# Layer 0 with 192 channels held as 128 and 64, and double C products with seven B products on GpSimd in the scan

## The edit

In layer 0 the tiles that feed q, k, v and the two MLP products hold channels 0 to 127 on 128 partitions, and channels 128 to 191 twice, on partitions 0 to 63 and 64 to 127. A product over channels is then one matmul of 128 rows and one of 64; the 64-row matmuls of two result tiles stand next to each other, one in the lower and one in the upper rows. In the second MLP product the last 64 output channels go to the lower and upper 64 partitions of one bank, for the first and the last four windows. PSUM banks are dealt out anew: q and k get four, v two, the first MLP product four. The normalized values are copied once more for the second set of 64 channels, and the result is stored by four transfers in place of one. In the scan a C product covers two steps, and GpSimd makes the B product in seven steps of a part, VectorE in 17.

```diff
-        xhat = sb("xhat", [PT, 2, NPAIR, C])
-        xnT = sb("xnT", [HC, 2, UW, WP])
+        xhat = sb("xhat", [PT, 2, NPAIR, 256])
+        xnT = sb("xnT", [128, 2, UW, WP])
...
+        part = lambda f: slice(WP * f, WP * f + WP)
+        cut = lambda f: slice(UH * f, UH * f + UH)
+        gate = lambda m: (6, 7, 4, 5, 6, 7)[m]
...
             def store(u, par):
-                dst = xn[:, :, bass.ds(u * UT + SHIFT * IMG, UT)].rearrange("a p t -> p a t")
-                sp.dma_start(dst, x1T[:, par]).then_inc(x1_out[par], 16)
+                dst = xrow[:, bass.ds(u * UT + SHIFT * IMG, UT)]
+                sp.dma_start(dst[0:128], x1T[:, par]).then_inc(x1_out[par], 16)
+                low = dst[128:C].rearrange("p (i c) -> p i c", i=WS)
+                lows = x1L[:, par].rearrange("p (i c) -> p i c", i=WS)
+                mid, end = IMG // 2, IMG // 2 - SHIFT
+                sp.dma_start(low[:, :, SHIFT:SHIFT + mid], lows[0:64]).then_inc(x1_out[par], 16)
+                sp.dma_start(low[:, :, SHIFT + mid:IMG], lows[64:128, :, 0:end]).then_inc(x1_out[par], 16)
+                sp.dma_start(low[:, :, 0:SHIFT], lows[64:128, :, end:mid]).then_inc(x1_out[par], 16)
...
-                ins.then_inc(ln_dve[which], 1)
+                ins.then_inc(hat_done[which], 1)
+                hold(dve, hat_done[which], u + 1, fence)
+                nc.vector.tensor_copy(xhat[:, which, :, C:256], xhat[:, which, :, 128:C]).then_inc(ln_dve[which], 1)
...
+                for m in range(0, MC, 2):
+                    if m == 0:
                         pe.wait_ge(x2_done, 2 * u + 2)
+                        if attn_u is not None:
+                            pe.wait_ge(qk_evac, 4 * attn_u + 4)
+                    elif m == 4:
+                        pe.wait_ge(gelu_done, MC * u + 2)
+                    w = lambda f: slice(128 * (m + f), 128 * (m + f) + 128)
+                    for f in range(2):
+                        pe.matmul(ps[:, gate(m + f), 0:UT], w1_sb[:, 0, w(f)], h2T[:, 0, :], start=True, stop=False)
+                    for f in range(2):
+                        mm = pe.matmul(ps[:, gate(m + f), 0:UT], w1_sb[part(f), 1, w(f)], h2T[part(f), 1, :],
+                                       start=False, stop=True)
+                    mm.then_inc(h_full, 1)
...
+                    if a == 0:
+                        pe.matmul(ps[:, 6, 0:UT], w2_sb[:, m, 0:128], g_sb[:, m, :], start=(m == 0), stop=False)
                     else:
+                        for f in range(2):
+                            pe.matmul(ps[part(f), 7, 0:UH], w2_sb[:, m, 128:C], g_sb[:, m, cut(f)], start=(m == 0), stop=False)
...
+                for e in (0, 2):
+                    for f in range(2):
+                        if e and not first:
+                            pe.wait_ge(x2_done, 2 * u - 1 + f)
+                        pe.matmul(ps[0:HC, 4 + e + f, 0:UT], wqkv_sb[:, 0, HC * (e + f):HC * (e + f) + HC], xnT[:, 0, :, 0:WT],
+                                  start=True, stop=False)
+                    for f in range(2):
+                        mm = pe.matmul(ps[0:HC, 4 + e + f, 0:UT], wqkv_sb[part(f), 1, HC * (e + f):HC * (e + f) + HC],
+                                       xnT[part(f), 1, :, 0:WT], start=False, stop=True)
                     mm.then_inc(qk_full, 1)
...
                 pair_scores(u, 0)
+                if not first:
+                    pe.wait_ge(gelu_done, MC * (u - 1) + 4)
                 pair_scores(u, 1)
...
-POOL_PAIRS = (3, 7)
-DVE_PAIRS = tuple(p for p in range(NPR) if p not in POOL_PAIRS)
+POOL_PAIRS = (3, 5, 7)
+POOL_STEPS = (3, 7, 11, 13, 15, 19, 23)
+DVE_STEPS = tuple(s for s in range(3 * NPR) if s not in POOL_STEPS)
...
-                    for s in range(STEPS):
+                    for s in range(0, STEPS, 2):
                         n = STEPS * v + s
-                        pool.wait_ge(scan_done, n + 1)
-                        after(pool, red_done, n - RP + 1)
-                        nc.gpsimd.tensor_tensor(pr[:, s % RP, :], hs[:, s % RH, :], c_u[:, d, s % NPR, :],
-                                                ALU.mult).then_inc(prod_done, 1)
-                        if s % 4 == 1:
-                            i = s // 4 + 1
-                            if i < len(POOL_STEPS):
-                                times_b(b, w, i)
-                            elif w + 1 < WI:
+                        pool.wait_ge(scan_done, n + 2)
+                        after(pool, red_done, n - RP + 2)
+                        nc.gpsimd.tensor_tensor(pr[:, s % RP:s % RP + 2, :], hs[:, s % RH:s % RH + 2, :],
+                                                c_u[:, d, s % NPR:s % NPR + 2, :], ALU.mult).then_inc(prod_done, 2)
+                        if s + 7 in POOL_STEPS:
+                            times_b(b, w, POOL_STEPS.index(s + 7))
+                        elif s + 7 - STEPS == POOL_STEPS[0]:
+                            if w + 1 < WI:
                                 times_b(b, w + 1, 0)
```

More of the change, by code:

```diff
@@ L32 @@
 NPAIR = UW // 2
+HW = UW // 2
+UH = UT // 2
 HID = 4 * C
@@ L53, in build_layer0 @@
 def build_layer0(nc, io, xn, n_units):
-    x_win, w_qkv, w_proj, w1, w2, cols0, b1c, pb, ident = io
+    x_win, w_qkv, w_proj, w1, w2, cols0, cols1, b1c, pb, ident = io
+    xrow = xn.rearrange("a p t -> (a p) t")
     with ExitStack() as ctx:
@@ L58, in build_layer0 @@
         ps = ctx.enter_context(nc.psum_tensor("a_psum", [128, 8, 512], F32))
-        wqkv_sb = sb("wqkv_sb", [HC, 2, 3 * C])
+        wqkv_sb = sb("wqkv_sb", [128, 2, 3 * C])
         wp_sb = sb("wp_sb", [HC, 2, C])
-        w1_sb = sb("w1_sb", [HC, 2, HID])
+        w1_sb = sb("w1_sb", [128, 2, HID])
         w2_sb = sb("w2_sb", [128, MC, C])
-        cols = sb("cols", [HC, 16])
+        cols = sb("cols", [HC, 6])
+        colw = sb("colw", [128, 10])
         b1_sb = sb("b1_sb", [128, MC])
@@ L85, in build_layer0 @@
         x2 = sb("x2", [PT, NPAIR, C])
-        h2T = sb("h2T", [HC, 2, UT])
+        h2T = sb("h2T", [128, 2, UT])
         g_sb = sb("g_sb", [128, MC, UT])
-        x1T = sb("x1T", [HC, 2, 2, UT])
+        x1T = sb("x1T", [128, 2, UT])
+        x1L = sb("x1L", [128, 2, UH])
         scores = lambda q: ps[:, 3 * (q % 2):3 * (q % 2) + 3, 0:2 * WT].rearrange("p r (a k) -> p r a k", a=2)
         score_rows = lambda q, w, r, hh: ps[WP * w:WP * w + WT, 3 * (q % 2) + r, WT * hh:WT * hh + WT]
-        LN1W, LN1B, QKB, VB, LN2W, LN2B, B2 = 0, 2, 4, 8, 10, 12, 14
+        QKB, VB = 0, 4
+        LN1W, LN1B, LN2W, LN2B, B2 = 0, 2, 4, 6, 8
+        part = lambda f: slice(WP * f, WP * f + WP)
+        cut = lambda f: slice(UH * f, UH * f + UH)
+        gate = lambda m: (6, 7, 4, 5, 6, 7)[m]
         w_in = sem("a_w_in")
@@ L102, in build_layer0 @@
         ln_act = [sem("a_ln1_act"), sem("a_ln2_act")]
+        hat_done = [sem("a_hat1"), sem("a_hat2")]
         t1_done, t2_done = sem("a_t1_done"), sem("a_t2_done")
@@ L129, in _ @@
         def _(sp):
-            for dst, src in ((wqkv_sb[:], w_qkv.rearrange("(a p) n -> p a n", a=2)),
-                             (wp_sb[:], w_proj.rearrange("(a p) n -> p a n", a=2)),
-                             (w1_sb[:], w1.rearrange("(a p) n -> p a n", a=2)),
+            for tile, w in ((wqkv_sb, w_qkv), (w1_sb, w1)):
+                sp.dma_start(tile[:, 0, :], w[0:128]).then_inc(w_in, 16)
+                sp.dma_start(tile[0:64, 1, :], w[128:C]).then_inc(w_in, 16)
+                sp.dma_start(tile[64:128, 1, :], w[128:C]).then_inc(w_in, 16)
+            for dst, src in ((wp_sb[:], w_proj.rearrange("(a p) n -> p a n", a=2)),
                              (w2_sb[:], w2.rearrange("(a p) n -> p a n", a=MC)),
-                             (cols[:], cols0), (b1_sb[:], b1c), (id_sb[:], ident),
+                             (cols[:], cols0), (colw[:], cols1), (b1_sb[:], b1c), (id_sb[:], ident),
                              (pb_sb[:], pb.unsqueeze(0).to_broadcast([PT, C]))):
@@ L142, in store @@
             def store(u, par):
-                dst = xn[:, :, bass.ds(u * UT + SHIFT * IMG, UT)].rearrange("a p t -> p a t")
-                sp.dma_start(dst, x1T[:, par]).then_inc(x1_out[par], 16)
-            sp.sem_inc(x1_out[0], 16)
-            sp.sem_inc(x1_out[1], 16)
+                dst = xrow[:, bass.ds(u * UT + SHIFT * IMG, UT)]
[6 more added lines that the diff above has]
+                sp.dma_start(low[:, :, 0:SHIFT], lows[64:128, :, end:mid]).then_inc(x1_out[par], 16)
+            sp.sem_inc(x1_out[0], 64)
+            sp.sem_inc(x1_out[1], 64)
             load(0, 0)
@@ L163, in last @@
                 store(u - 1, 1 - par)
-                sp.wait_ge(x1_out[0], 16 * half + 16)
-                sp.wait_ge(x1_out[1], 16 * half + 16)
+                sp.wait_ge(x1_out[0], 64 * half + 64)
+                sp.wait_ge(x1_out[1], 64 * half + 64)
             units(sp, step, last)
@@ L170, in _ @@
         def _(pool):
-            pool.wait_ge(w_in, 16 * 8)
+            pool.wait_ge(w_in, 16 * 13)
```

(113 more changed lines are left out.)

## The program it belongs to

```python
# layer 0, on x of (16, 56, 56, 192): shifted windows of 7x7, 6 heads of 32 channels
xn = layernorm(x, ln1_w, ln1_b)
q, k, v = (windows(roll(xn, -3)) @ qkv_w + qkv_b)       # 192 -> 3 * 192
o = softmax(q @ k.T * 32 ** -0.5) @ v
x = x + roll(windows_back(o @ proj_w + proj_b), 3)
h = gelu(layernorm(x, ln2_w, ln2_b) @ mlp_w1 + mlp_b1)   # 192 -> 768
x = x + h @ mlp_w2 + mlp_b2                              # 768 -> 192
# layer 1, four directions of 3136 tokens, 16 states n for each of 192 channels d
x_dbl = einsum('bkdl,kcd->bkcl', cross_scan(x), x_proj_weight)
dts, Bs, Cs = split(x_dbl, [12, 28])
dts = softplus(dts @ dt_projs_weight + dt_projs_bias)
h_t = exp(dt_t * A) * h_prev + (dt_t * x_t) * B_t        # the scan, per d and n
y_t = sum_n h_t * C_t
out = layernorm(cross_merge(y + Ds * x), ln_weight, ln_bias)
```

## Baseline

| | us |
|---|---|
| median of 3 runs | 22967.06 |
| lowest, highest | 22964.62, 22971.02 |
| the profiled execution's own time | 22945.61 |
| its span in the profile | 22943.7 |

### One profiled run, no edit

The page is one execution under the profiler, slowest core; times in us unless marked ns, Lnnn a source line. Parts: engine busy times, 40 slices in busy tenths (PEclk is TensorE's granted clock), DMA queues, the critical chain, the costliest instruction groups (busy, mean ns, idle before and its releaser), DMA issues. The chain is left out here.

```text
span 22943.7 us, 293200 instructions
## 1 busy us (share of the span) xinstructions
PE 17647.8 (77%) x83608; PEld 6309.6 (28%) x83608; DVE 19727.5 (86%) x21620; ACT 9704.4 (42%) x14887; POOL 16120.9 (70%) x8708
## 2 busy tenths in 40 slices
PE   8999999999997777777777777777777777777731
PEld 5555555653221111111111111111111111111111
DVE  5555555457998999999999999999999999999976
ACT  3333333335775444444444444444444444444420
POOL 0000000004666999999999999999999999999977
PEclk9999999999898677667766777677677767777665
DMA  0000000004666555555555555555555555555566
GB/s 18 15 15 15 15 14 15 15 15 149 228 228 190 118 119 120 119 118 119 120 120 118 119 120 120 118 119 120 120 118 119 120 119 118 119 120 119 118 142 165
DMA packets 926428, 2417.73 MB, mean 105 GB/s; under 512 B 69222, under 2 KB 278632, under 8 KB 909872
## 3 DMA queue, kind: packets, MB, share of 16 engines
q1 hardware_dynamic: 925232, 2404.98, 46.2%
HBM read 1897.33 MB, written 507.38 MB: 105 GB/s over the span
## 5 line engine op out<-in xcount | busy, mean ns | idle before, releaser
L1175 POOL TENSOR_TENSOR c_pr<-c_hs,c_c_u 128x784 f32<-128x784 f32 x6144 | 11225.8, 1850 | 754.4 <-DVE c_hs L1139 752.9
L1082 ACT ACTIVATE c_psum<-c_dt_u,c_a_neg 128x784 f32<-128x784 f32 x6144 | 5641.7, 918 | 8509.9 <-DVE c_hs L1139 8467.0
L1027 PE MATMUL c_psum<-c_pr,c_red 128*64 128x392 f32 x24576 | 7518.7, 729 | 0.8 <-POOL c_pr L1175 0.8
L1016 PE MATMUL c_psum<-c_br_u,c_sel 48*128 48x512 bf16 (+1 forms) x9216 | 3209.3, 441 | 3987.6 <-DVE c_dbx L1119 3891.5
L1139 DVE TENSOR_TENSOR_SCAN c_hs<-c_psum,c_carry,c_dbx 128x784 f32<-128x784 f32 x3456 | 6260.4, 1840 | 0.0
L1119 DVE TENSOR_TENSOR c_dbx<-c_u_u,c_psum 128x784 f32<-128x784 f32 x4608 | 4367.8, 948 | 50.3 <-PE c_psum L1016 50.3
L177 POOL TENSOR_TENSOR a_xpb<-a_x_sb,a_pb_sb 98x768 f32<-98x768 f32 x128 | 231.1, 1805 | 5050.3 <-DVE a_x L262 5038.3
L1016 PEld LDWEIGHTS c_psum<-c_br_u,c_sel 48*128 48x128 bf16 x9216 | 557.1, 102 | 8483.8 <-DVE c_dbx L1119 7964.9
L1164 POOL TENSOR_TENSOR c_dbp<-c_u_u,c_bp_u 128x784 f32<-128x784 f32 x1536 | 2851.9, 1857 | 40.9 <-DMA c_c_u<-scr_bc 40.9
L1027 PEld LDWEIGHTS c_psum<-c_pr,c_red 128*64 128x64 f32 x24576 | 1808.2, 181 | 3530.2 <-issue 2298.6
L1139 DVE TENSOR_TENSOR_SCAN c_hs<-c_psum,c_carry,c_dbp 128x784 f32<-128x784 f32 x1152 | 2127.1, 1846 | 0.0
(11 more groups left out here) (105 smaller groups left out, 18134.1 us busy)
## 6 DMA issues: line engine op xcount, KB each, us to landing
c_c_u<-scr_bc SPq DMA_DIRECT2D x512, 1568.0 KB, 26.9
c_dt_u<-scr_dt SPq DMA_DIRECT2D x512, 588.0 KB, 7.4
c_u_u<-scr_u SPq DMA_DIRECT2D x512, 588.0 KB, 10.7
c_bp_u<-scr_bc SPq DMA_DIRECT2D x512, 392.0 KB, 20.3
scr_dt<-p_dt_o SPq DMA_DIRECT2D x384, 392.0 KB, 2.7
scr_u<-p_u_o SPq DMA_DIRECT2D x384, 392.0 KB, 2.4
scr_y<-c_y_sb SPq DMA_DIRECT2D x256, 294.0 KB, 14.4
d_yin<-scr_y SPq DMA_DIRECT2D x32, 2352.0 KB, 14.6
```

Source lines behind the costliest of these rows:

```text
L1016: mm = pe.matmul(b_ps[:, n0:n1], sel[:, s % NPR, :], br_u[:, d, n0:n1], start=True, stop=True)
L1027: mm = pe.matmul(Y(3 * w + q)[64 * h:64 * h + 64, :], red[:], pr[:, s % RP, HT * h:HT * h + HT], start=(p == 0 and opens(w)), stop=(p == N ...
L1082: nc.scalar.activation(dA(s), dt_u[:, d, s // NPR, :], ACT.Exp, scale=a_neg[:, k, s:s + 1]).then_inc(exp_done, 1)
L1175: nc.gpsimd.tensor_tensor(pr[:, s % RP, :], hs[:, s % RH, :], c_u[:, d, s % NPR, :], ALU.mult).then_inc(prod_done, 1)
```

## Expected

TensorE was taken to bound layer 0 and VectorE the scan, with GpSimd nearly full. 22967 less 540 (layer 0) and 205 (scan) gave 22222, said as 22220 us, range 22000 to 22480.

## Measured

Faster: a run takes 2.9% less time than it did.

The changed kernel takes 22310.02 us (median of 4 runs, 22294.96 to 22319.57) against 22966.44 (median of 4 runs): a ratio of 0.9713, 95% interval 0.9696 to 0.9730, 656 us less.

What follows compares the result with a forecast made beforehand.

Steps and rivals of the forecast that it cites:

- That pairs overlap: Layer 0: the new 64-row matmul pairs run side by side, as two 64-column scan matmuls do in 0.88 us together.
- The size of layer 0: Layer 0: matmul slots removed save near 6 us a unit, 4.2 us after waits; over 128 units 540 us.
- The scan's pair on which the prediction leaned: Scan: two 64-column matmuls of 392 columns side by side take 0.88 us together, little more than one alone.
- That waits would eat part of it: Layer 0: TensorE waits for second layer norm and ScalarE's affine, VectorE limits attention; near 6 us becomes 4.2 a unit.
- The scan, predicted 205 us: Scan: one B product less on VectorE per part, 0.86 us each over 256 parts, 220 us, taken as 205.
- The discount of 15 us for a nearly full GpSimd: Scan: GpSimd's 31 products make 56.7 us a part, nearly full, so 205 us is taken instead of 220.
- The other side: Layer 0 pairs don't overlap, copy and store cost 190 us; GpSimd limits the scan, +150: about 23300 us; slower 0.04.
- A double C product, feared at over 3.8 us: Scan, slower case: a double product over 3.8 us makes GpSimd the limit, adding 150 us.

## Afterwards

### Why the direction was right and layer 0's share too large

The kernel became 656 us faster, 22966 to 22310, where the prediction had 745 (540 in layer 0, 205 in the scan), for two causes that don't touch each other. In layer 0, 415 us, mainly because the 64-row matmuls of two result tiles overlap when one reads the lower and one the upper rows. In the scan, 224 us, because one B product in each of 256 parts left VectorE, which is that stage's limit. Edits of the one stage left the other's time within 5 us.

Where a unit of layer 0 spends TensorE's time, from start to start of its matmuls, as means of the units in which the clock was full throughout (71, 50 and 2 of them), in us:

| | before | changed | changed, but both matmuls of each pair on the same rows |
|---|---|---|---|
| q and k | 5.51 | 4.64 | 5.87 |
| v | 3.17 | 2.74 | 3.31 |
| first MLP product | 8.07 | 7.11 | 9.08 |
| second MLP product | 8.58 | 6.86 | 6.86 |
| waits | 2.85 | 3.24 | 2.46 |
| all else | 12.45 | 12.60 | 12.60 |
| unit | 40.62 | 37.18 | 40.17 |

- **That pairs overlap: right, and the main cause.** With both matmuls of each pair in q, k, v and the first MLP product put on the same rows, and nothing else changed, a pair went from 0.86 to 1.51 us and the kernel to 22873 us: 563 us slower. So 3.0 of the 3.4 us that a unit gained at full clock are the overlap. What remains is a balance of larger terms: the second MLP product, whose packing that run left alone, fell by 1.71 us, and 1.16 us of waits for copies out of the PSUM banks of q, k and v are gone; against that the 128-row and 64-row matmuls, when they don't overlap, take 1.50 us more than the 96-row ones, and TensorE waits longer in the attention part. No run took these terms apart. For the second MLP product the trace suggests overlap too: four 64-column matmuls of 196 columns take 0.80 us, where two 128-row matmuls of 392 columns take 1.50.
- **The size of layer 0, predicted 540 us and measured 415: the step that failed.** The sum took away whole matmul slots (3 of 12 in each MLP product, 2 of 8 in q and k, a quarter of v), near 6 us a unit, and priced what was left at a slot each. The matmuls of these products shrank by only 4.0 us. TensorE loses about 0.2 us each time it goes over between 128-row and 64-row matmuls: a single pair takes 0.86 us and, with the order changed so that two pairs stand in a row, the two take 1.52, so a pair alone is 0.66 and the passage 0.2; two 128-row matmuls take 1.50 us and four in a row 2.83, so the passage the other way costs 0.17. The first MLP product has six such passages and fell from 8.07 to 7.11 us, where nine slots of 0.67 make 6.0. The scan's pair on which the prediction leaned stood already at 0.88 us beside 0.68 for one matmul in layer 0, and the sum left that difference out. The Trainium skill, page "TensorEngine Tiling (Array Packing)", section "Key Properties", states "Changing tiling mode (not just tile) drains the TensorE". By that rule 64-row pairs pay at both ends, and the trace agrees, with about 0.2 us at each.
- **That waits would eat part of it: right in kind, far too large in size.** The prediction gave back about 1.8 of its 6 us. New waits did come: after q and k TensorE waited about 0.3 us for the second layer norm, which has the new copy, after v 0.46 us for ScalarE's affine, ahead of the second MLP product 0.4 us for a gelu; VectorE waited 0.58 us in the softmax for ScalarE's first exponential, which stands behind the gelus and a table load. But before the change TensorE had waited 0.85 us in q and k for ScalarE's copies out of their banks and 0.31 us for VectorE's copies of v; with more banks these waits are gone. Together its waits grew by 0.39 us and the rest by 0.15. So a gain taken 2 us too large met a loss taken more than 1 us too large: that 4.2 us a unit came as near to the measured 3.3 as it did is in part luck.
- **The clock: not in the sum at all.** Within layer 0 all or part of the projection ran at half clock (all of it: granted 0.50, 5.44 us instead of 2.84) in 43 of 127 units before, 53 after and 125 without the overlap, at 2.2 to 2.5 us a unit. It took little of this change's gain (3.40 us at full clock, 3.26 on average, by the starts of the residual add that closes a unit), but a third of the loss without overlap (1.5 of 4.43 us a unit). With the passages between row sizes reduced, the same effect turned a unit that is 0.13 us shorter at full clock into a kernel 60 us slower. In all of them TensorE waits 0.72 us for VectorE's copies between small matmuls just before the projection; why the clock falls in one unit and not in the next wasn't found.
- **The scan, predicted 205 us: right.** One product less is 0.86 us from start to start, 256 times 220 us; measured 224. With the seventh product given back to VectorE the kernel took 22542 us, 232 more. The discount of 15 us for a nearly full GpSimd wasn't needed: with single C products GpSimd was busy 3962 of 4000 us and the time was the same, 22311. The double products cut GpSimd's busy time to 3851 us, and none of that reaches the end.
- **The other side, no overlap and a GpSimd over its limit, didn't come.** The prediction priced its first half at 1.5 us a unit for the copy and the store's many pieces. Without the overlap a unit did become 1.17 us longer than before on average, but not for that reason: at full clock it was 0.45 us shorter, and the slow projection, in 125 units in place of 43, made the difference. A double C product, feared at over 3.8 us, took 3.52.

### What to carry to other kernels

Packing 64-row matmuls in pairs pays by the pair, and the passages between 128 and 64 rows have to be priced: here about 0.2 us each, a third of a 392-column f32 matmul. Take a unit's time at full clock and at half clock apart before judging an order of matmuls, because a better order can lose by the clock. On a stage bound by one engine, count that engine's work from start to start; room made on the next fullest engine was worth nothing here, and the work moved there fitted without it.

### What had not been expected

- The granted clock falls inside a stretch in which TensorE is busy nine tenths of the time (1822 of 2000 us, mean clock 0.97), in the rows looked at for the projection and what follows at once, and an edit of other matmuls moves how often: 43, 53, 99 or 125 of 127 units. Two kernels with the changed layer 0 and another scan had it in 51 and 52, so the 53 is no accident of one execution.
- VectorE's recorded durations grew in one execution without costing time. In the profile of the changed kernel its scans on GpSimd's B products have a median of 2.02 us, where they had 1.85 before. The double C products and the seventh B product are not the reason: the kernel with pairs on the same rows has the same scan stage, and there they take 1.85 us, as they do with single C products. These lines are of those two, in that order:

```profile
L1176 DVE TENSOR_TENSOR_SCAN c_hs<-c_psum,c_carry,c_dbp x1344: 1836/1846/1870, 7605.1 to 21948.8; 128x784 f32<-128x784 f32 x192
```

```profile
L1176 DVE TENSOR_TENSOR_SCAN c_hs<-c_psum,c_carry,c_dbp x1344: 1831/1845/1858, 7038.2 to 21385.3; 128x784 f32<-128x784 f32 x192
```

What makes the durations grow stays open. The stage is equally long in all three (14461 to 14465 us), and in the changed kernel a B product followed by a scan still takes 0.86 us from start to start:

```profile
10016.98 1.12 DVE L1156 TENSOR_TENSOR c_dbx<-c_u_u,c_psum 128x784 f32<-128x784 f32 x1
...
10017.84 2.02 DVE L1176 TENSOR_TENSOR_SCAN c_hs<-c_psum,c_carry,c_dbx 128x784 f32<-128x784 f32 x1
...
10019.60 1.12 DVE L1156 TENSOR_TENSOR c_dbx<-c_u_u,c_psum 128x784 f32<-128x784 f32 x1
```

The records overlap, so a sum of mean durations would have shown a slower VectorE in a faster scan.
